# Gated delta-rule layer with FP4 feed-forward: weights quantised inside the first turns, work moved between engines, and new instruction orders

## What was changed

- Loads: x rows come first, and the weights of the feed-forward layer are loaded in three parts between them.
- The first seven turns (-3 to 3) are replaced by a hand-ordered list on each engine (`head`), in which the quantisation and the transposes of the weights stand in pieces.
- The gate bias, a matrix product with one row, becomes an addition on VectorE (`biased`). Two products of `spread_decays` become one.
- The products of the triangular inverse are stored so that the sums run over neighbouring elements.
- `whole_a`, `state_decayed`, `key_ends` and `x_out` go from GpSimd to VectorE; `eights_a` and `key_decays` go from VectorE to GpSimd.
- Other PSUM banks are used for most stages, and every engine has a new order inside a turn. On TensorE, eight stages now stand between the end of `update_low` (waited for by `state`) and `turn_o`.

```diff
-            return prod[:, m * w ** 3:(m + 1) * w ** 3].rearrange("p (i j k) -> p i j k", i=w, j=w)
+            return prod[:, m * w ** 3:(m + 1) * w ** 3].rearrange("p (i k j) -> p i j k", i=w, k=w)
...
+            def head():
+                load_xc(0)
+                load_down()
+                load_xa(0)
+                load_projection()
+                load_xa(1)
+                load_gate_up_a()
+                load_xa(2)
+                store_gram(0)
+                load_lane(0)
+                load_gate_up_b()
+                load_xa(3)
...
+            def eights_a(m):
+                pool.wait_ge(fours_ready, m + 1)
+                right(nc.gpsimd, 0, 4)
+                right(nc.gpsimd, 1, 4).then_inc(eights_1, 1)
...
+            def half_tanh(m):
+                act.wait_ge(z_ready, m + 1)
+                nc.scalar.activation(pack[:, m & 1, A_S:B_S + 1],
+                                     z[:].rearrange("p (g h) -> p g h", h=H).unsqueeze(2).broadcast_to([P, 2, 2, H]), ACT.Tanh, scale=0.5).then_inc(tanh_ready, 1)
...
+            def spread_decays(m):
+                pe.wait_ge(gram_ready, min(m + 2, NT))
+                if at_an_end(m):
+                    pe.wait_ge(gcm_ready, m + 1)
+                if m == 1:
+                    pe.wait_ge(o_ready, m)
+                nc.tensor.matmul(ps_c1[:, 0:HALVES * B], sel[:].rearrange("p h j -> p (h j)"), gcm[:, m & 1], start=True, stop=True).then_inc(gc_done, 1)
...
+            def project_vg(m):
+                pe.wait_ge(state_ready, max(m - 2, 0))
+                if at_an_end(m):
+                    pe.wait_ge(vb_ready, m)
+                for c in range(KC):
+                    last = nc.tensor.matmul(ps_c0[:, 0:D + NG], oxT[:, 1, c, :], wprojT[:, c, 2 * D:NPROJ], start=(c == 0),
+                                            stop=(c == KC - 1))
+                last.then_inc(vg_projected, 1)
...
-                nc.tensor.matmul(ps_tr[:, D:D + NG], ones_row[:], bias[:], start=False, stop=True).then_inc(vg_projected, 1)
...
+                turn_rd(2)
+                turn_gate_up_1()
+                turn_gate_up_0()
+                solve_low(2)
+                turn_xq(0)
+                turn_gate_up_3()
+                gram_high(4)
+                project_qk(5)
+                turn_gate_up_2()
+                solve_high(2)
+                turn_gate_up_5()
+                gram_low(4)
+                turn_gate_up_4()
+                spread_decays(3)
+                turn_gate_up_6()
+                turn_gate_up_7()
+                update_high(2)
+                turn_down_0()
+                attend_low(2)
+                update_low(2)
+                turn_down_1()
+                attend_high(2)
+                gate_up_1(0)
+                gate_up_0(0)
+                gate_up_2(0)
+                read_high(3)
+                project_vg(5)
+                turn_o(2)
+                turn_kq(5)
+                read_low(3)
...
+                at(n + 2, project_qk)
+                at(n - 1, solve_high)
+                at(n - 4, turn_hq)
+                at(n, spread_decays)
+                at(n - 1, solve_low)
+                at(n - 3, gate_up_2)
+                at(n - 1, update_high)
+                at(n - 3, gate_up_1)
+                at(n - 1, update_low)
+                at(n - 3, gate_up_0)
+                at(n - 1, attend_low)
+                at(n + 2, project_vg)
+                at(n - 1, attend_high)
                 at(n - 4, down_low)
-                at(n - 1, update_low)
-                at(n + 2, project_vg)
-                at(n - 1, update_high)
+                at(n, read_high)
+                at(n - 2, turn_xq)
+                at(n + 2, turn_kq)
+                at(n - 1, turn_o)
+                at(n + 3, turn_xn_a)
+                at(n, read_low)
                 at(n - 4, down_high)
-                at(n - 1, turn_o)
-                at(n, read_high)
-                at(n - 3, turn_hq)
-                at(n - 2, turn_xq)
-                at(n, read_low)
+                at(n + 2, gram_high)
                 at(n - 1, attention_out)
                 at(n, turn_rd)
-                at(n + 2, gram_high)
-                at(n - 2, gate_up_0)
                 at(n + 2, gram_low)
-                at(n - 2, gate_up_1)
-                at(n, solve_low)
-                at(n - 2, gate_up_2)
-                at(n + 3, turn_xn_a)
-                at(n, solve_high)
-                at(n + 3, project_qk)
-                at(n, attend_low)
-                at(n + 1, spread_decays)
-                at(n + 3, turn_kq)
-                at(n, attend_high)
-
-            turns(turn, None, turned_weights)
+
+            head()
+            for n in range(4, NT + 4):
+                turn(n)
...
             def right_sums(w, count):
-                return nc.vector.tensor_reduce(
-                    mid[:, 0:count * w * w].rearrange("p (c k) -> p c k", k=w),
-                    prod[:, 0:count * w ** 3].rearrange("p (c j k) -> p c k j", j=w, k=w), AX_X, ALU.add)
+                return nc.vector.tensor_reduce(mid[:, 0:count * w * w],
+                                               prod[:, 0:count * w ** 3].rearrange("p (c j) -> p c j", j=w),
+                                               AX_X, ALU.add)
...
+            def down_w_max():
+                dve.wait_ge(w_down_loaded, 16)
+                block_max(qw_down, w_down_rows, KC * F)
...
+            def gu_a_max():
+                dve.wait_ge(wga_loaded, 16)
+                block_max(qw_a, w_gu_rows[:, 0:GU_A], GU_A).then_inc(gu_a_maxed, 1)
...
+            def key_ends(m):
+                dve.wait_ge(kt_placed, 16 * B * m)
+                dve.wait_ge(tok_ready, m + 1)
+                nc.vector.tensor_tensor(kt[:].rearrange("p (h j) -> p h j", h=H), raw[:, m & 1, D:2 * D].rearrange("p (h j) -> p h j", h=H),
+                                 over(tok[:, m & 1, 2], DH), ALU.mult).then_inc(kt_ready, 1)
...
+            def whole_a(m):
+                if at_an_end(m):
+                    dve.wait_ge(eights_ready, m + 1)
+                right(nc.vector, 0, 8).then_inc(whole_1, 1)
...
+            def state(m):
+                dve.wait_ge(update_half, m + 1)
+                if at_an_end(m):
+                    dve.wait_ge(updated, m + 1)
+                new = ps_c0[:].rearrange("p (g o i) -> p g o i", o=2, i=DH)
+                for o in range(2):
+                    last = nc.vector.scalar_tensor_tensor(S[:, :, o], new[:, :, o], pm[:, o:o + 1], S_old[:, :, o], ALU.mult, ALU.add)
+                last.then_inc(state_ready, 1)
+
...
+            def biased(m):
+                dve.wait_ge(vg_projected, m + 1)
+                nc.vector.tensor_tensor(z[:], ps_c0[:, D:D + NG], bias[:], ALU.add).then_inc(z_ready, 1)
...
+            def state_decayed(m):
+                nc.vector.tensor_tensor(S_old[:].rearrange("p g o i -> p g (o i)"), S[:].rearrange("p g o i -> p g (o i)"),
+                                 over(gcs[:], 2 * DH), ALU.mult)
...
+            def x_out(m):
+                dve.wait_ge(x_taken, m + 1)
+                nc.vector.tensor_tensor(blocks(xq[:]), blocks(qx["r"][:, 0:D]), over(qx["scale"][:, 0:NB_X], FP4_BLOCK), ALU.mult).then_inc(xq_ready, 1)
...
+                zero()
+                norm_sums(0)
+                norm_floor(0)
+                norm_guess(0)
+                down_w_max()
+                biased(0)
+                v_beta(0)
+                norm_sums(1)
+                to_lanes(0)
+                biased(1)
+                norm_floor(1)
+                lanes_even(0)
+                lanes_odd(0)
+                gu_a_max()
+                gu_a_scale()
+                norm_guess(1)
+                decay_scan(0)
+                decayed_gram(0)
...
+                at(n + 1, to_lanes)
+                at(n - 4, h_take)
+                at(n - 2, keep_x2)
+                at(n + 1, lanes_even)
+                at(n - 1, read_scaled)
+                at(n - 1, residual)
+                at(n, fours_d)
+                at(n, tokens_odd)
+                at(n - 4, h_out)
+                at(n + 1, lanes_odd)
+                at(n - 2, x_max)
+                at(n + 2, norm_sums)
+                at(n + 1, v_beta)
+                at(n, eights_b)
+                at(n, key_ends)
+                at(n - 2, x_scale)
+                at(n - 2, x_inverse)
+                at(n, eights_c)
+                at(n - 2, x_grid)
+                at(n, eights_d)
+                at(n + 2, norm_floor)
+                at(n + 1, decay_scan)
+                at(n - 2, x_add)
                 at(n + 1, read_scales)
+                at(n + 1, to_tokens)
+                at(n, whole_a)
+                at(n - 1, state)
+                at(n, whole_b)
+                at(n - 2, x_take)
+                at(n - 3, hidden)
+                at(n + 2, norm_guess)
+                at(n + 2, biased)
```

(335 more changed lines are left out.)

1119 lines of the change are left out of this document (689 added, 430 removed).

## The program it belongs to

```python
def attention(x, Wqkv, Wg, bg, Wb, bb, Wout):      # x is layer-normed
    q, k = l2norm(...), l2norm(...)                # per head, from x @ Wqkv.T
    alpha = sigmoid(x @ Wg.T + bg)
    beta = sigmoid(x @ Wb.T + bb)
    for t in range(T):                             # S is 16x16 per batch and head
        Sk = S @ k_t
        S = a * (S - b * Sk k_t^T) + b * v_t k_t^T
        o_t = S @ q_t
    return out @ Wout.T

def fp4_linear(x, w):
    return fp4_quant_dequant(x) @ fp4_quant_dequant(w).T

def ffn(x, w_gate, w_up, w_down):
    h = silu(fp4_linear(x, w_gate)) * fp4_linear(x, w_up)
    return fp4_linear(h, w_down)

x = x + attention(layernorm(x), ...)
x = x + ffn(layernorm(x), ...)
```

## Where the time went without the edit

| What | Value |
|---|---|
| Time of the kernel, median of 3 | 1695.65 us |
| Time of the profiled execution | 1696.99 us |
| Span of the profiled execution | 1695.3 us |
| TensorE matmul (PE) busy | 1522.6 us, 90% |
| TensorE weight load (PEld) busy | 1026.7 us, 61% |
| VectorE (DVE) busy | 1379.8 us, 81% |
| ScalarE (ACT) busy | 781.0 us, 46% |
| GpSimd (POOL) busy | 849.4 us, 50% |
| Mean granted TensorE clock | 0.96 of full speed |
| Mean DMA share over the span, queue 1 | 30.5% |

### Its profile

The page is one execution under the profiler, slowest core; times in us unless marked ns, Lnnn a source line. Parts: engine busy times, 40 slices in busy tenths (PEclk is TensorE's granted clock), DMA queues, the critical chain, the costliest instruction groups (busy, mean ns, idle before and its releaser), DMA issues.

```text
span 1695.3 us, 99399 instructions
## 1 busy us (share of the span) xinstructions
PE 1522.6 (90%) x44962; PEld 1026.7 (61%) x44962; DVE 1379.8 (81%) x3286; ACT 781.0 (46%) x2256; POOL 849.4 (50%) x1869
## 2 busy tenths in 40 slices
PE   4288999999999999999999999999999999999996
PEld 2155666666666666666666666666666666666664
DVE  2857888898888888888988988898888889888863
ACT  3234445445444544544454454545444544544322
POOL 2235546555555555555555545555554655555420
PEclk9579999999999999999999999999999999999988
DMA  3132323333333333333333333333332333333220
GB/s 99 27 74 41 72 58 77 65 72 61 69 71 69 66 66 72 60 72 68 70 67 68 71 62 66 73 71 62 74 68 63 71 66 72 61 75 68 64 41 13
DMA packets 467562, 110.35 MB, mean 65 GB/s; under 512 B 415810, under 2 KB 450242, under 8 KB 467138
## 3 DMA queue, kind: packets, MB, share of 16 engines
q1 hardware_dynamic: 467138, 104.00, 30.5%
HBM read 53.58 MB, written 41.94 MB: 56 GB/s over the span
## 4 chain that ended last, share of the span: by engine, by line
DVE 59%; PE 16%; issue 9%; POOL 9%; ACT 5%; DMA 1%; SPq 0%; DVEq 0%; POOLq 0%; ACTq 0%
DVE ta L990 5%; DVE mid L984 5%; DVE gam L1180 4%; PE ps_c L738 3%; PE ps_f L690 3%; DVE qh_r L929 3%; DVE tok L1172 3%; DVE qh_amax L916 3%; DVE S L1066 3%; DVE qh_r L938 3%; DVE qh_r L934 3%; DVE ss L1024 2%; PE ps_c L815 2%; DVE hid L1190 2%; POOL ln_a L432 2%
## 5 line engine op out<-in xcount | busy, mean ns | idle before, releaser
L756 PE MATMUL ps_f<-wguT,xqT 128*128 128x512 f32 (+1 forms) x768 | 353.5, 584 | 1.0 <-ACT xqT L597 1.0
L445 POOL TENSOR_TENSOR xq<-qx_r,qx_scale 128x256 f32<-128x256 f32 x64 | 75.2, 1176 | 344.1 <-DVE qx_r L938 344.1
L763 PE MATMUL ps_f<-wdT,hqT 128*128 128x256 f32 (+1 forms) x768 | 216.9, 412 | 3.2 <-DVE hid L1191 2.2
L756 PEld LDWEIGHTS ps_f<-wguT,xqT 128*128 128x128 f32 x768 | 131.2, 190 | 90.7 <-issue 65.2
L1091 DVE TENSOR_TENSOR x<-ps_c,xc 128x256 f32<-128x256 f32 x64 | 27.2, 425 | 173.2 <-PE ps_c L815 173.2
L763 PEld LDWEIGHTS ps_f<-wdT,hqT 128*128 128x128 f32 (+1 forms) x768 | 133.6, 193 | 42.0 <-issue 23.1
L542 ACT ACTIVATE junk<-xa 128x256 f32<-128x256 f32 x64 | 26.7, 416 | 277.5 <-DMA xa<-in_x 277.5
L319 POOL TENSOR_TENSOR prod<-ta 128x512 f32<-128x512 f32 x64 | 68.9, 1076 | 143.9 <-DVE ta L990 143.9
L858 PE MATMUL ps_tr<-wprojT,oxT 128*128 128x512 f32 x256 | 134.5, 650 | 1.4 <-ACT oxT L631 1.4
L748 PEld LDWEIGHTS ps_qk<-KQ,KP 32*32 32x32 f32 x8192 | 84.5, 106 | 61.8 <-issue 56.7
L720 PEld LDWEIGHTS ps_c<-R,tpa 32*32 32x32 f32 x8192 | 81.5, 106 | 63.2 <-issue 63.1
(11 more groups left out here) (163 smaller groups left out, 3753.5 us busy)
## 6 DMA issues: line engine op xcount, KB each, us to landing
gram_dram<-gram SPq DMA_DIRECT2D x64, 256.0 KB, 3.3
lane<-gram_dram SPq DMA_DIRECT2D x64, 256.0 KB, 3.3
ta_dram<-ta SPq DMA_DIRECT2D x64, 256.0 KB, 2.3
tpa<-ta_dram SPq DMA_DIRECT2D x512, 32.0 KB
xa<-in_x SPq DMA_DIRECT2D x64, 128.0 KB, 2.7
ktz<-kt SPq DMA_DIRECT2D x512, 16.0 KB
xc<-in_x SPq DMA_DIRECT2D x64, 128.0 KB, 3.4
out_dram<-outb SPq DMA_DIRECT2D x64, 128.0 KB, 2.6
```

The lines of the kernel that those rows point to most:

```text
L445: nc.gpsimd.tensor_tensor(blocks(xq[:]), blocks(qx["r"][:, 0:D]), over(qx["scale"][:, 0:NB_X], FP4_BLOCK), ALU.mult).then_inc(xq_ready, 1)
L756: last = nc.tensor.matmul(FFN_BANKS[i][:, 0:hi - lo], xqT[:, c, :], wguT[:, c, lo:hi], start=(c == 0), stop=(c == KC - 1))
L763: last = nc.tensor.matmul(ps_f2[:, 0:D], hqT[0:w, c, :], wdT[0:w, c, :], start=(c == 0), stop=(c == FC - 1))
```

## Expected

The prediction took TensorE to bound the steady state, VectorE second: 1696 - 96 (turns) - 30 (start) = 1570 us, then some 0.4 us a turn lost between engines, so about 1595 us, range 1550 to 1645.

## Timing with the edit

Run time went up by 12.1%.

The changed kernel takes 1903.36 us (median of 4 runs, 1885.05 to 1911.84), the kernel before 1695.48 us. The ratio is 1.121, 95% interval 1.112 to 1.129. The forecast was 1595 us, so the sign was wrong as well as the size.

What follows compares the result with a forecast made beforehand.

Steps and rivals of the forecast that it cites:

- a turn 22.4 us of work plus about 0.4 us of waits: Steady turn on TensorE: 1.5 us less than 24.3 us, or 96 us over 64 turns.
- what full engines lose to each other: Steady turns: two nearly full engines in fixed orders lose some 0.4 us a turn, giving about 1595 us.
- The prediction's other side: VectorE sets 23.2 us plus 1.5 us of waits a turn, kernel near 1705 us; slower given chance 0.06.
- TensorE's work a turn: Steady turn: 22.9 us of TensorE work falls by 0.5 us to 22.4 us, bias product gone, spread decays in one product.
- The wait for the state: TensorE's one wait a turn, on VectorE, 1.35 us; stages placed before the reading fill most of it.
- VectorE's work: Second limit, 20.7 us a turn before; expected 21 to 21.5 us, close but under TensorE.
- The sums over neighbouring elements: Large sums on VectorE fall from 1.10 us towards 0.68 us, about 1 us a turn with the small ones.
- The moved stages: VectorE gains a product and a scaling of 512, 0.68 us each, and two of 256: about 2.3 us.
- the scaling to the grid: VectorE's x_grid, 1299 ns for 256 elements, perhaps held up by GpSimd, which now has less to do.
- The start: First 212 us, 76 of them idle on TensorE: spreading the weight work saves about 30 us.

## Looking back

### Why the prediction was wrong

**The main cause.** In its list of DMA issues the change puts eight small key copies between the store of the triangular inverse and the eight loads that bring it back to TensorE. Issuing them takes SyncE 6.5 us. The path store, keys, loads, solve, gate-up, silu, hidden, inverse is a closed loop, so this time lies in every turn. With these two groups swapped and nothing else touched the kernel took 1690.7 us instead of 1903.4 us (1695.5 us before the change). A turn became 3.5 us shorter, not 6.5 us: without the keys in between, the loads wait some 2 us for the store to land, and other limits, the queue's own among them, then hold the turn at 24.2 us.

**The clock made more than half of the loss.** TensorE waited 3.2 us a turn for the loads (102.5 us in 32 waits), and after each wait the granted clock was 0.50, half speed, for several microseconds. The stages from the solve to the last gate-up product, which lie in the same loop, took 12.7 us in one such turn. With 3.2 us of useless matrix products in the pause they took 9.4 us, the clock stayed at 1.00 and the kernel took 1769.4 us, 134 us less. So of the 213 us that the order cost, 134 came back with the clock, and about 79 us are the order at the full clock.

**The step that failed** was "a turn 22.4 us of work plus about 0.4 us of waits", to which the sum added 0.4 us for what full engines lose to each other. From 500 to 1400 us a turn took 28.4 us: TensorE worked 25.0 us, part of it at half clock, and stood idle 3.3 us, nearly all of it in the wait for the loads. The step counted the two busy engines, TensorE and VectorE, and took the rest as fitting in. It put the issue of the transfers at nothing: SyncE has no share in the table of busy engines, but it issued about 14 us of DMAs a turn, in order. In the kernel before, the loads were issued 2 us after the store, and the product that needs them came 8.0 us after their last issue. The change shortened this distance and lengthened the path at the same time. Both could be read from the diff and from the queue's timeline before. The order of the two groups is not the whole miss: with it mended the kernel still took 1690.7 us, 96 us above the 1595 us forecast.

**The rival that was priced was the wrong one.** The prediction's other side had VectorE as the limit, at 24.7 us a turn, and the kernel at 1705 us. (Its own terms, 0.4 us a turn more and 30 us less in the start, give about 1692 us.) VectorE's busy time fell, from 1379.8 to 1303.3 us. With the largest moved product back on GpSimd the kernel took 1899.3 us, no different. No rival had the DMA queue in it.

**TensorE's work a turn** was forecast at 22.4 us. The changed kernel itself took 25.0 us, because of the clock. With the loads first and four of the eight key copies issued by ScalarE, the fastest variant, a turn of 24.43 us held 1.80 us of idle time, so 22.6 us of work: near the forecast once the clock is back. The wait for the state, 1.35 us a turn, did vanish, as forecast.

**VectorE's work** was forecast at 21 to 21.5 us a turn, a little more than before. From 500 to 1400 us it was 19.8 us (busy 629.0 of 900 us, turns of 28.4 us), against 21.0 us before (769.5 us, turns of 24.5 us): it fell. The sums over neighbouring elements fell from 1098 and 1052 ns to 676 ns, as forecast. The moved stages cost 1045 + 724 + 417 + 468 ns, 2.7 us, more than the 2.3 us assumed, mostly through the product of 512, which took 1045 ns. Other instructions of the same shape became much shorter: the scaling to the grid from 1299 to 418 ns, the token sum from 967 to 262 ns, the scan from 1112 to 726 ns. In the kernel before itself the shortest of each 64 took 418, 257 and 710 ns, so something held up most of the others. That it was GpSimd is an inference; no run isolated it. The Trainium skill, page "SBUF — State Buffer", section "SBUF: two separate sides", says that an operation of VectorE with two SBUF inputs and one of GpSimd that reads SBUF take turns at one port pair, each whole. The trace agrees in direction: GpSimd's busy time fell from 849.4 to 680.4 us and the three became shorter.

**The start** was forecast to save 30 us. The first output was issued at 161.8 us instead of 191.3 us: 29.5 us, right. In the six variants it was issued between 158.0 and 165.3 us.

**What the rest of the change is worth.** With the loads first, start and turns come to 0.9967 of the time before: 26 us gained at the start (165.3 against 191.3), and 24.17 us a turn against 23.84 us before (averages of 63 turns). Part of what TensorE and VectorE gained is used up by SyncE's queue, which is taken for some 20 us of that turn: of 65.5 us that TensorE stood idle from 500 to 1400 us, it waited 24.6 us for keys and loads, and 17.3 us for VectorE. With four of the key copies issued by ScalarE the turn is 23.57 us and the kernel takes 1659.8 us, 2% faster than before. With all eight there it takes 1820.0 us, since 6.3 us of issues in one piece hold up ScalarE's other stages. Among the full turns of the kernel with four on ScalarE, from 500 to 1400 us, a turn is 24.1 us with 22.6 us of TensorE work in it; the idle rest is spread over waits for VectorE (12.2 us in all), the loads (11.0 us), ScalarE (8.2 us) and others, and what sets them was not settled.

### What to carry to other kernels

Count the issuing queue as an engine: add up its issues a turn (here 6.5 us for the eight keys and 4.3 us for the eight loads), and look what stands between a store and the loads that depend on it. Before an order is changed, follow the loops that close from one turn to the next through every engine, DMA queues included, and compare the longest with the busiest engine. A pause of TensorE of a few microseconds can cost more than its length: here the work behind a pause of 3.8 us ran at half clock, and because that work lies in the loop, it made the loop another 3.3 us longer.

### What the runs showed of the hardware

- A DMA issue took SyncE about half a microsecond here, whatever its size: most often 0.59 us for 16 KB of keys, 0.49 us for 32 KB of the inverse, 0.43 us for 128 KB of x. Some took 1.2 to 2 us, so eight keys came to 6.5 us, 0.8 us each. ScalarE was no slower: its copies of keys took 0.61 us in the median, and 6.3 us for eight. Many small transfers cost issue time here, not bandwidth: the DMA engines were busy 27% of the span.
- Seven added matrix products a turn made the kernel 134 us faster, because they kept the granted clock at 1.00 from 800 to 1100 us, where it was 0.87 without them.
- A sum of 512 elements in groups of 8 took 676 ns with the groups' elements side by side, and 1052 to 1098 ns with a distance of 8 between them. The product that writes the new layout took 1045 ns on VectorE, against 692 ns for another product of 512. All 64 took 1039 to 1099 ns; what costs this was not isolated.
